# An eight-core transformer block: the attention stage as 32 slots of one tile each

## The edit

The second stage becomes 32 slots. A slot holds the attention product of one tile, two chunks of Q of the next group, and the transposes of the tile before. The attention of tile i frees one block of `qT` in every chunk, or one row block, and the next group's two chunks are written there, in a layout that alternates from group to group (`qblock`, `qchunk`). The chunks of the first group are computed ahead, four of them into the PSUM tiles of the attention. In the last group's slots, which have no Q to compute, the column sums of w2 take that place, a quarter each, into the PSUM of the Q chunks. The orders of the other engines follow the slots: three roundings and clips in a slot, statistics directly followed by the reciprocal, and the addition of the bias one tile ahead. Twenty pieces of w1 instead of 16 are made ternary in the first stage, which leaves 88 halves instead of 96.

```diff
--- before.py
+++ after.py
@@ -197,27 +197,28 @@
     xb2 = S("xb2"); csm = S("csm"); rwd = S("rwd"); bcm = S("bcm"); cbd = S("cbd")
 
 
-    NQ1 = 16
-    wseq = [("m1", i) for i in range(32)] + [("m2", i) for i in range(20)]
-    for i in range(12):
+    NQ1 = 20
+    wseq = [("m1", i) for i in range(32)] + [("m2", i) for i in range(18)]
+    for i in range(14):
         wseq.append(("q1", i))
-        wseq.append(("m2", 20 + i))
-    wseq += [("q1", i) for i in range(12, NQ1)]
-    wstep = [j for j in range(NT) for _ in range(3 if j < NT // 2 else 2)]
-    assert len(wseq) == len(wstep) == 80
-    of_step = [[i for i in range(80) if wstep[i] == j] for j in range(NT)]
+        wseq.append(("m2", 18 + i))
+    wseq += [("q1", i) for i in range(14, NQ1)]
+    NW = len(wseq)
+    wstep = [j for j in range(NT) for _ in range(3 if j < NW - 2 * NT else 2)]
+    assert len(wstep) == NW
+    of_step = [[i for i in range(NW) if wstep[i] == j] for j in range(NT)]
     m1_last = max(i for i, w in enumerate(wseq) if w[0] == "m1")
     m2_last = max(i for i, w in enumerate(wseq) if w[0] == "m2")
     q1_first = min(i for i, w in enumerate(wseq) if w[0] == "q1")
     q1_load = {w[1]: i for i, w in enumerate(wseq) if w[0] == "q1"}
-    NW = len(wseq)
     STEP_M1 = wstep[m1_last] + 1
     STEP_M2 = wstep[m2_last] + 1
     assert wstep[q1_first] >= STEP_M1 + 3 and STEP_M2 + 1 < NT
 
     N1H = 2 * (32 - NQ1)
     NH = N1H + 2 * 32
-    HG = NH // NG
+    halves = [list(range(3 * t, min(3 * t + 3, NH))) for t in range(NT)]
+    assert 3 * (NT - 2) >= NH
 
     def w1_src(i):
         c, qd = i // 4, i % 4
@@ -258,6 +259,23 @@
 
     def rows(dram, t):
         return dram[t * 128:(t + 1) * 128, :]
+
+    def qblock(s, e, i):
+        r, k = (e // 2, i) if s % 2 == 0 else (i, e // 2)
+        o = r * 1024 + (e % 2) * 512 + k * 128
+        return qT[:, o:o + 128]
+
+    def qchunk(s, e):
+        q4 = qT[:, :].rearrange("p (r k) -> p r k", r=4)
+        if s % 2 == 0:
+            return q4[:, e // 2, (e % 2) * 512:(e % 2 + 1) * 512]
+        o = (e % 2) * 512 + (e // 2) * 128
+        return q4[:, :, o:o + 128]
+
+    def qpsum(s, e):
+        if s == 0 and 2 <= e < 6:
+            return patt[(e - 2) // 2][:, (e % 2) * 512:(e % 2 + 1) * 512]
+        return qps[e % 2][:, :]
 
     z1T3 = z1T[:, :].rearrange("p (c t) -> p c t", c=8)
 
@@ -345,17 +363,17 @@
                     nad.inc(gp.tensor_tensor(out=nacc[:, :], in0=nacc[:, :], in1=b,
                                              op=ALU.add))
 
-            for s in range(NG):
-                norm_add(s, 0)
-                norm_add(s, 1)
-                xb(4 * s)
-                norm_add(s, 2)
-                norm_add(s, 3)
-                xb(4 * s + 1)
-                for e in range(4, 8):
-                    norm_add(s, e)
-                xb(4 * s + 2)
-                xb(4 * s + 3)
+            for e in range(7):
+                norm_add(0, e)
+            xb(0)
+            norm_add(0, 7)
+            for t in range(NT):
+                s, i = t // 4, t % 4
+                if t + 1 < NT:
+                    xb(t + 1)
+                if s + 1 < NG:
+                    norm_add(s + 1, 2 * i)
+                    norm_add(s + 1, 2 * i + 1)
 
             for g in range(NG):
                 for m in range(32):
@@ -467,18 +485,21 @@
 
             def q_chunk(s, e):
                 sc.wait_ge(qmm.h, 8 * s + e + 1)
+                ps = qpsum(s, e)
+                src = ps
                 if s == 0 and e == 0:
                     sc.wait_ge(kvr.h, 1)
                     sc.wait_ge(tpd.h, NT)
-                if s >= 1 and e == 0:
-                    sc.wait_ge(atm.h, 4 * s)
-                sc.activation(out=qT[:, e * 512:(e + 1) * 512], in_=qps[e % 2][:, :],
-                              func=AF.Identity, scale=kvc[:, e:e + 1],
-                              bias=kvc[:, 8 + e:9 + e])
+                if s >= 1:
+                    sc.wait_ge(atm.h, 4 * (s - 1) + e // 2 + 1)
+                if s % 2 == 1:
+                    src = ps.rearrange("p (r k) -> p r k", r=4)
+                sc.activation(out=qchunk(s, e), in_=src, func=AF.Identity,
+                              scale=kvc[:, e:e + 1], bias=kvc[:, 8 + e:9 + e])
                 if s >= 1 or e >= 2:
                     sc.wait_ge(nad.h, 8 * s + e - 1)
                 qrd.inc(sc.activation(out=sq[:, (e % 2) * 512:(e % 2 + 1) * 512],
-                                      in_=qps[e % 2][:, :], func=AF.Square,
+                                      in_=ps, func=AF.Square,
                                       bias=cols[:, C_BQ + e:C_BQ + e + 1]))
 
             def z1_norm(t):
@@ -500,23 +521,29 @@
             boutl.inc(sc.dma_start(out=boutb[:, :], in_=bout_d.broadcast_to([128, D])), 16)
             for h in range(3):
                 load_w2(h)
-            for s in range(NG):
-                for e in range(8):
-                    q_chunk(s, e)
-                    if e % 2 == 1:
-                        round2(HG * s + e // 2)
-                sc.wait_ge(qnm.h, s + 1)
-                qns.inc(sc.activation(out=qst[:, (s % 2) * 8:(s % 2) * 8 + 4],
-                                      in_=mis[:, 16:20], func=AF.Sqrt))
-                for i in range(4):
-                    t = 4 * s + i
-                    ln_std(NT + t, 1.0 + EPS, cst[:, 1:2])
-                    store_x2(t)
-                    if i >= 1:
-                        z1_norm(t - 1)
-                    round2(HG * s + 4 + 2 * i)
-                    round2(HG * s + 5 + 2 * i)
-                z1_norm(4 * s + 3)
+            for e in range(7):
+                q_chunk(0, e)
+            for t in range(NT):
+                s, i = t // 4, t % 4
+                if t == 0:
+                    q_chunk(0, 7)
+                elif (t - 1) // 4 + 1 < NG:
+                    q_chunk((t - 1) // 4 + 1, 2 * ((t - 1) % 4) + 1)
+                if t >= 1:
+                    z1_norm(t - 1)
+                for h in halves[t][:2]:
+                    round2(h)
+                if i == 0:
+                    sc.wait_ge(qnm.h, s + 1)
+                    qns.inc(sc.activation(out=qst[:, (s % 2) * 8:(s % 2) * 8 + 4],
+                                          in_=mis[:, 16:20], func=AF.Sqrt))
+                if s + 1 < NG:
+                    q_chunk(s + 1, 2 * i)
+                for h in halves[t][2:]:
+                    round2(h)
+                ln_std(NT + t, 1.0 + EPS, cst[:, 1:2])
+                store_x2(t)
+            z1_norm(NT - 1)
 
 
             def square(k):
@@ -603,14 +630,30 @@
                     te.wait_ge(wql.h, 16 * 8)
                 if k == 1:
                     te.wait_ge(kve.h, 2 * NT)
-                if k >= 2:
+                if k >= 8:
                     te.wait_ge(qrd.h, k - 1)
+                elif k >= 6:
+                    te.wait_ge(qrd.h, k - 5)
                 for c in range(8):
-                    mm = te.matmul(out=qps[e % 2][:, :],
+                    mm = te.matmul(out=qpsum(s, e),
                                    lhsT=wq[:, c * D + e * 128:c * D + (e + 1) * 128],
                                    rhs=z1T[:, c * T + s * 512:c * T + (s + 1) * 512],
                                    start=(c == 0), stop=(c == 7))
                 qmm.inc(mm)
+
+            def column_sums(r0, r1):
+                for r in range(r0, r1):
+                    te.wait_ge(q2d.h, N1H + 2 * r + 2)
+                    if r == 0:
+                        te.wait_ge(gbd.h, 1)
+                        te.wait_ge(qrd.h, 8 * NG)
+                    for hh in range(2):
+                        mm = te.matmul(out=qps[hh][0:4, :],
+                                       lhsT=gb4[:, r * 4:(r + 1) * 4],
+                                       rhs=w2q[:, r * D + hh * 512:r * D + (hh + 1) * 512],
+                                       start=(r == 0), stop=(r == 31))
+                if r1 == 32:
+                    csm.inc(mm)
 
             def z_transposes(t):
                 te.wait_ge(z1d.h, t + 1)
@@ -629,49 +672,47 @@
                     te.wait_ge(wol.h, 16 * 8)
                 if t >= 2:
                     te.wait_ge(x2d.h, t - 1)
+                if t == 0:
+                    te.wait_ge(qrd.h, 6)
                 for c in range(8):
                     if i == 0:
                         te.wait_ge(qrd.h, 8 * s + c + 1)
                     for hh in range(2):
                         mm = te.matmul(out=patt[t % 2][:, hh * 512:(hh + 1) * 512],
-                                       lhsT=qT[:, c * 512 + i * 128:c * 512 + (i + 1) * 128],
+                                       lhsT=qblock(s, c, i),
                                        rhs=wout[:, c * D + hh * 512:c * D + (hh + 1) * 512],
                                        start=(c == 0), stop=(c == 7))
                 atm.inc(mm)
 
-            for s in range(NG):
-                q_mm(s, 0)
-                q_mm(s, 1)
```

(130 more changed lines are left out.)

## The computation

```python
def attn(x, Wqkv, bqkv, Wout, bout):
    q, k, v = split(x @ Wqkv + bqkv, 3)
    q = q / norm(q); k = k / norm(k)               # over the last axis
    kv = sum(k * v, axis=-2)                       # one row of 1024
    return (q * kv) @ Wout + bout
def ffn(x):
    h = layernorm(x) * g1 + b1l
    h = gelu(h @ ternary(w1).T + b1)               # hidden 4096
    h = layernorm(h) * g2 + b2l
    return h @ ternary(w2).T + b2
def ternary(w):
    s = 1 / mean(abs(w))
    return clip(round(w * s), -1, 1) / s
x = x + attn(layernorm(x), ...)
x = x + ffn(x)
```

## The kernel as it stood

| What | us |
|---|---|
| Profiled execution, time | 1673.92 |
| Span of its slowest core (the cores: 1660.3 to 1672.4) | 1672.4 |
| TensorE busy, 320 to 720, per 50 us | 32.3 to 37.6, granted clock 0.81 to 0.88 |
| VectorE / ScalarE / GpSimd busy there, per 50 us | 23 to 27 / 22 to 25 / 15 to 19 |
| TensorE: attention of one tile, one Q chunk, transposes of one tile, norm sums of a group | 3.45, 1.73 to 1.76, 0.85 to 1.01, 0.80 |
| ScalarE: the two passes over a Q chunk, normalising one tile | 0.77 + 0.68, 1.24 |
| VectorE: residual of one tile, its two statistics and their sum | 1.28, 0.70 + 0.68 + 0.21 |
| VectorE: one clip of a half | 0.59 |
| GpSimd: one norm addition, adding the bias to a tile | 1.27, 2.49 |
| Landing of a 256 KB load of w2, median | 3.9 |

### One profiled run, no edit

One profiled execution on the slowest core, in us unless ns is written; L12 is line 12 of the kernel. 1 busy time (PEld: TensorE's weight loads), 2 busy tenths in 40 slices (PEclk: granted clock), 3 DMA queues, 4 the chain that ended last, 5 costly groups with the idle time before them and its releaser, 6 DMA issues.

```text
span 1672.4 us, 22503 instructions; the slowest of 8 cores (1660.3 to 1672.4 us)
## 1 busy us (share of the span) xinstructions
PE 1466.3 (88%) x6841; PEld 670.9 (40%) x6940; DVE 955.0 (57%) x1539; ACT 738.1 (44%) x1137; POOL 749.1 (45%) x453
## 2 busy tenths in 40 slices
PE   2799999657766667769999999999999999999998
PEld 1344444323323233334444444444444444444443
DVE  2577898355544554477429449267285293492662
ACT  1577765444445444555217136054073271460640
POOL 2133233622343324426509439259086194391680
PEclk9799999888887888889999999999999999999999
DMA  9799975555334553340020110110200201102001
GB/s 198 215 271 290 265 224 177 101 164 170 101 120 150 164 151 108 119 140 1 22 80 1 51 51 1 64 38 1 76 26 26 76 1 51 51 1 76 26 2 51
DMA packets 53838, 163.04 MB, mean 97 GB/s; under 512 B 6228, under 2 KB 6232, under 8 KB 53592
## 3 DMA queue, kind: packets, MB, share of 16 engines
q10 hardware_dynamic: 30528, 85.57, 17.2%
q1 hardware_dynamic: 18584, 67.65, 11.8%
q0 software_dynamic: 4608, 8.39, 3.3%
HBM read 136.41 MB, written 33.55 MB: 102 GB/s over the span
## 4 chain that ended last, share of the span: by engine, by line
PE 69%; DMA 12%; ACT 6%; issue 4%; DVE 4%; DVEq 3%; POOL 2%; ACTq 1%; POOLq 0%
PE y2p L704 26%; PE y1p L688 26%; PE kvps L576 7%; DMA wst<-w2t 4%; DMA wst<-w1t 4%; DMA wkv<-wqkv 3%; PE q1ps L609 3%; ACT r L461 2%; PE patt L636 2%; PE q0ps L609 2%; DVEq L898 1%; DMA wout_sb<-wout 1%; DVE z1T L882 1%; DVE stA L761 1%; DVEq L763 1%
## 5 line engine op out<-in xcount | busy, mean ns | idle before, releaser
L688 PE MATMUL y1p<-z1T,w1q 128*128 128x512 bf16 x2000 | 453.8, 381 | 15.8 <-ACT h4r L539 12.1
L372 POOL TENSOR_TENSOR accq<-accq,sqb 128x512 f32<-128x512 f32 x248 | 421.2, 1699 | 67.9 <-ACT sqb L527 35.6
L704 PE MATMUL y2p<-w2q,h4T 128*128 128x512 fp8e4 x2048 | 444.6, 379 | 0.0
L938 DVE TENSOR_SCALAR h4T<-h4r,cols_sb 128x512 bf16<-128x512 bf16 x256 | 294.7, 1151 | 68.1 <-ACT h4r L539 67.8
L688 PEld LDWEIGHTS y1p<-z1T,w1q 128*128 128x128 fp8e4 x2048 | 194.5, 98 | 273.9 <-issue 55.7
L704 PEld LDWEIGHTS y2p<-w2q,h4T 128*128 128x128 bf16 x2048 | 200.5, 98 | 239.7
L576 PE MATMUL kvps<-wkv,z1T 128*128 128x512 bf16 x999 | 230.8, 387 | 14.7 <-DMA wkv<-wqkv 13.4
L539 ACT ACTIVATE h4r<-y1p,cols_sb,mc 128x512 bf16<-128x512 f32 x256 | 196.4, 770 | 75.0 <-PE y1p L688 73.4
L527 ACT ACTIVATE sqb<-h4r 128x512 f32<-128x512 bf16 x256 | 160.1, 625 | 82.0 <-POOL accq L372 81.7
L958 DVE SCALAR_TENSOR_TENSOR x2r<-y2p,sB,x2r 128x1024 f32<-128x1024 f32 x32 | 41.1, 1284 | 234.2 <-PE y2p L704 233.5
L311 POOL TENSOR_TENSOR acc<-acc,vb 128x1024 f32<-128x1024 f32 x32 | 75.8, 2370 | 208.8 <-DVE vb L811 208.8
(11 more groups left out here) (89 smaller groups left out, 1331.8 us busy)
## 6 DMA issues: line engine op xcount, KB each, us to landing
xr<-x SPq DMA_DIRECT2D x64, 512.0 KB, 6.0
wst<-w1t ACTq DMA_DIRECT2D x48, 512.0 KB, 6.4
wst<-w2t ACTq DMA_DIRECT2D x32, 512.0 KB, 6.9
x2scr<-xr ACTq DMA_DIRECT2D x32, 512.0 KB, 3.0
wst<-w2t ACTq DMA_DIRECT2D x64, 256.0 KB, 3.9
x2r<-x2scr SPq DMA_DIRECT2D x32, 512.0 KB, 3.3
out<-x2r SPq DMA_DIRECT2D x32, 512.0 KB, 2.6
wst<-w1t ACTq DMA_DIRECT2D x32, 256.0 KB, 4.5
```

Of the source, the lines that this page charges most:

```text
L372: aqd.inc(gp.tensor_tensor(out=a, in0=a, in1=b, op=ALU.add))
L688: mm = te.matmul(out=y1p[m % 2][:, :], lhsT=w1q[:, c * H + m * 128:c * H + (m + 1) * 128], rhs=z1T[:, c * T + g * 512:c * T + (g + 1) * 51 ...
L704: mm = te.matmul(out=y2p[t % 2][:, hh * 512:(hh + 1) * 512], lhsT=h4T[:, m * 512 + i * 128:m * 512 + (i + 1) * 128], rhs=w2q[:, m * D + hh ...
L938: h4d.inc(dv.tensor_scalar(out=h4T[:, m * 512:(m + 1) * 512], in0=hr, scalar1=cols[:, C_G2 + m:C_G2 + m + 1], scalar2=None, op0=ALU.mult))
```

## Forecast, written ahead of the run

The prediction bounded a second-stage slot by VectorE, ScalarE and the loads, the loads highest at 9.5 us, and put it at 10.2 us. Its terms, 1673.2 - 75 - 14 + 2, gave 1586 us, range 1548 to 1632.

## Timing with the edit

Change in run time: -7.9%.

The changed kernel takes 1541.53 us (median of four runs, 1538.32 to 1542.69) against 1673.24 us before: a ratio of 0.9212, 95% interval 0.9194 to 0.9229. For the run with the slot order alone further down, one of four runs is used, since in the others the cores of a die showed the lower clock of a disturbed run, which several kernels here, the one before too, have now and then; the undisturbed die of two of these runs took 1547.0 and 1542.7 us at most, in line with the 1549.5 us of the run used.

A forecast was written before the change was run, and what follows sets the result against it.

The forecast's parts named there:

- the pace of a slot: Second stage: one slot, handling one tile, was put at 10.2 us, with the group handover and longer landings included.
- VectorE about 8.5: Second stage: VectorE has 7.6 us of work a slot, about 8.5 us with a round trip to ScalarE.
- ScalarE 6.9: Second stage: ScalarE has 6.9 us of work a slot, three roundings of 2.4 us together among it.
- the loads 9.5: Second stage: a rounding lets the load two halves on start, so three halves take 1.5 x (5.43 + 0.9) = 9.5 us.
- 32 slots and the end: Output weight's landing to first Gelu: 32 x 10.2 + 7 = 333 us replace 408 us, 75 us less.
- the handovers: Second stage: the handover per group, with longer landings, was included in the 10.2 us put for a slot.
- The evacuation of the transposes: Second stage: a 2.65 us term in VectorE's work for a slot.
- The three clips: Second stage: a 1.77 us term in VectorE's work for a slot.
- TensorE's bound: Second stage: TensorE needs 3.45 + 2 x 1.75 + 1.0 + 0.2 = 8.2 us a tile.
- The column sums: Leave the third stage, 14.0 us less there, and fill second-stage slots that have no Q chunks.
- Four more weight pieces in the first stage: First stage, where TensorE is busy: four more pieces were put at 2 us of added time.
- The way to the other side: Second stage: engines wait around a 14.5 us cycle a slot; stage 471 us, kernel 1724 us; chance of slower 0.03.

## Afterwards

### Why the prediction was right in direction and wrong in size

**The main cause.** The time fell by 132 us because each group's two halves, which had left every engine waiting in turn, now run side by side: with the order alone changed, the first-stage share and the column sums as before, the kernel took 1551.1 us against 1674.3, 123 us of it. From the first attention product to the first Gelu the stage fell from 407.2 to 289.8 us, from 13.3 to about 9 us a tile. This had been forecast, by the argument that no engine has more than about 8.5 us of work a tile. Some 4.8 us of the gain are luck: the output weight, behind which the stage starts, landed 4.2 us sooner, a moment that varies by as much among kernels with the same start.

**The step that failed** is the pace of a slot (one tile), put at 10.2 us. Three lower bounds stood behind it: VectorE about 8.5, ScalarE 6.9, and the loads 9.5, worked out as 1.5 x (5.43 + 0.9). The third was taken as the binding one and was mis-sized. The 5.43 us came from the chain of waits, which shows a load only where it was the last thing that something needed, so that it picks the late ones: the ten on it in this stage took 3.97 to 7.38 us, in the median 5.4, where the median of all such loads of w2 was 3.9. In the changed kernel that is 3.5 us, although the stage moves about 205 GB/s instead of about 135, and among the waits of the 86 roundings none for a load is listed. With 3.5 the same expression gives 1.5 x 4.4 = 6.6 us, under VectorE's bound. 32 slots and the end were put at 333 us and took 289.8, 43 us less; the forecast was 44.5 us too long. With VectorE's 8.5 us in the place of the loads' 9.5, and the same 0.7 us for the handovers, the sum would have given 32 x 9.2 + 7 = 301 us and 1554 us for the kernel, an estimate from the prediction's own terms.

**What binds in its place** is VectorE's own list: between two residuals in mid-group 8.03 us pass with 0.65 us of gaps. When each tile's two statistics were computed twice, 39 us of VectorE, the kernel took 1580.9 us, 39.4 more. That bound had been put at 8.5 us, right within half a microsecond, and set aside as the smaller one. In part its closeness is luck, since two of its terms were off in opposite directions. The evacuation of the transposes was put at 2.65 us, eight times the mean of one, but neighbours overlap and eight of them last 2.11 us. The three clips were put at 1.77 us and last 2.36: they take 0.79 us in the mean, not the 0.59 read before, because more of them now run beside GpSimd's additions. With GpSimd's bias addition cut to 8 columns of 1024 they fell to 0.53 us and the kernel to 1512.9 us. At a group's end VectorE's list is not the limit: the row norms wait for the last Q chunk, and this step takes 9.8 to 11.6 us.

**TensorE's bound** was put at 8.2 us a tile and is 7.35. It held 1.0 us for the transposes of a tile, read as if at the full clock; those read took 0.85 to 1.01 us at a granted clock of 0.50, and at the full clock they take 0.45.

**The terms that held.** The column sums were put at 14.0 us; the third stage is 13.4 us shorter. What was left out is that they make TensorE the slower engine in the last slots, where VectorE waits 5.0 us for it: with the sums put back into the third stage alone the kernel took 1548.2 us, so that moving them is worth 6.7 us net. Four more weight pieces in the first stage were put at 2 us; the last accumulation of that stage starts at the same 297.4 us. The way to the other side, a cycle of engines waiting for each other at 14.5 us a slot, did not come about: the longest steps, at the handovers, are 11.6 us.

**The clock.** The granted clock was 0.81 to 0.88 in the stage and is 0.91 to 0.97 in the three groups read, as the gaps closed; what the clock alone is worth in the 117 us, no run separates. The Trainium skill, page "TensorE: Matmul & The Clock Gate", section "What's actually happening", says that the clock goes to 1.2 GHz when the array idles and back to 2.4 GHz when it is busy. The traces agree: behind 3.75 us of waiting for the last Q chunk the granted clock was 0.56 and a Q chunk took 3.33 us; with the transposes done twice TensorE had waited only 0.87 us at that place, the clock was 1.00 and the chunk took 1.89 us.

### What to carry to other kernels

A duration read from the chain of waits belongs to the instances that came last; for a bound on a new order take the median of all, and ask of each bound whether anything in the old trace ever waited for it at that rate. When phases with different busy engines are merged, add up each engine's work for one slot: the longest list is the pace, and here it was right within half a microsecond between the handovers, if partly by luck. Count overlapping neighbours by their starts, and take a duration together with the clock at which it was read. Then see what the merging itself makes dearer: instructions that share something with an engine that used to stand still.

### What the runs showed of the hardware

VectorE's clips depend on what GpSimd does. The clip of 128 x 512 from int8 to fp8 took 0.43 us with GpSimd idle, and two of them took 2.55 us beside a bias addition and the norm addition behind it; statistics (0.68 us) and residuals (1.28 us) did not change. The Trainium skill, page "GPSIMD Engine Reference", section "1. Specifications", says that GpSimd shares its SBUF interfaces with VectorE and contends with VectorE instructions of some modes or with two inputs in SBUF. The slower clips agree with it. The clip has one tensor input, so it is not the case of two inputs; whether it runs in such a mode, no run here shows.

More work on an engine made the kernel faster: with each tile's transposes done twice on TensorE it took 1534.6 us, 7.0 us less than the changed kernel, at a granted clock of 0.980 to 0.988 per core instead of 0.972 to 0.978. The handovers from group to group account for most of it: the seven together took 71.5 us instead of 78.8. A group whose handover had the full clock took about 33 us there; in the changed kernel, with handovers at the low clock, about 36.
